# A kernel of stacked cross-attention layers on one core: the 128x128 transposes of the attention probabilities as 32x32 squares on VectorE and a move through DRAM

## What was changed

The step "turn" of the four attention blocks leaves TensorE. VectorE transposes each of the 4 x 4 squares of 32x32 of a head within its band of 32 partitions, from one tile to another. The queue of SyncE stores the tile of 256 KB in DRAM, and a new step "land" loads it back with the squares exchanged between the bands. Each piece of that load is a row of 128 elements. So that such rows are whole, the keys are put into another order before the scores (key 4k + b stands at place 32b + k), which the copies that write the keys, the masks and the reading of the values' moving operand follow; the value rows stay where they are. The two rings of four tiles become one set of eight, from which a unit takes three at different times (exponentials, turned squares, landed tile), with the tile's number behind the stroke in ORDER. ORDER is drawn up anew: other interleaving, other banks, and of the PSUM copies that stay, 14 fewer go to VectorE in all (kv, q, rT, nT, values taken together). SyncE's other transfers (weights of block "three", next inputs, rows of the experts, results) get steps of their own in the order ("again", "next", "fetch", "stow", "out").

```diff
-RING = 4
+TILES = 8
...
-soft.one:03 xn.fuse:20 q.one:10s/6 kv.one:23s/5 q.one:11s/2 inv.one:00 soft.one:01 scores.one:10/13 inv.one:03
-values.one:00s/4 inv.one:13 values.one:01s/7 soft.one:10 inv.one:10 turn.one:12s/6 turn.one:11v/5 turn.one:13s/0
...
+inv.one:02 turn.one:01/2 kv.one:20s/0 turn.one:03/3 scores.one:10/31 turn.one:02/4 scores.one:11/24 land.one:03/5
+soft.one:13/3 inv.one:11 inv.one:10 land.one:01/4 soft.one:12/1 values.one:01s/0 land.one:00/2 inv.one:13
...
@@ -346,11 +369,11 @@
                 return bin_xnT[s][:].unsqueeze(2)
             return xnT[s][:, :, 0:nv, :]
-        probs = [sb(f"probs{i}", [P, GROUP, P]) for i in range(RING)]
-        probsT = [sb(f"probsT{i}", [P, GROUP, P]) for i in range(RING)]
-        gate_bias = probsT[3][:, 0:2, :].rearrange("p g n -> p (g n)")
+        probs = [sb(f"probs{i}", [P, GROUP, P]) for i in range(TILES)]
+        turned_out = nc.dram_tensor("turned_out", (BATCH * len(PAIRED) * UNITS, P, GROUP * P), F32).ap()
+        gate_bias = probs[TILES - 1][:, 0:2, :].rearrange("p g n -> p (g n)")
         masks_in = vals[2][:, 0:P + 32]
         causal_f = masks_in[:, 0:P]
         positions = vals[2][:, 2 * P:3 * P].bitcast(I32)
...
@@ -367,12 +390,20 @@
         names = ("fuse",) + PAIRED
         unit_no, turn_no, block_no, inv_no, shared_no, norm_no, xn_no, roped_no, gu_no, masked_no = {}, {}, {}, {}, {}, {}, {}, {}, {}, {}
+        tile, tile_before, last_on, stored_no, landed_no = {}, {}, {}, {}, {}
         def units_at_once(block):
             return UNITS if block in ("self", "cross") else 2
+        def occupy(step, b):
+            tile[step], tile_before[step] = b, last_on.get(b)
+            last_on[b] = step
         for kind, block, q, i in STEPS:
             banks = BANKS[kind, block, q, i]
+            if kind in ("soft", "turn", "land"):
+                occupy((kind, block, q, i), banks[-1])
             if kind == "scores":
                 if block == "fuse":
                     scores.plan(banks[0], (block, q, 0))
...
@@ -408,25 +443,30 @@
                     gu_no[q, i] = len(gu_no)
             if (kind, block) in STATISTICS:
                 norm_no[STATISTICS[kind, block], q] = len(norm_no)
         first = {}
         for step in STEPS:
             first.setdefault(step[:2], step)
-        place = {step: n for n, step in enumerate(STEPS)}
-        unit_at = {n: unit for unit, n in unit_no.items()}
-        def turn_before(unit):
-            n = unit_no[unit]
-            if n < RING:
-                return None
-            before = unit_at[n - RING]
-            block, q, u = unit
-            filled = ("scores", block, q, u // units_at_once(block))
-            return ("turn", *before) if place[("turn", *before)] > place[filled] else None
+        def wait_free(eng, step):
+            b, before = tile[step], tile_before[step]
+            if before is None:
+                if b == TILES - 1:
+                    eng.wait_ge(s_bias, 6)
+                return
+            kind, block, q, i = before
+            if kind == "soft" and block == "fuse":
+                attended.wait_full(eng, ("turn", block, q, i))
+            elif kind == "soft":
+                eng.wait_ge(s_turned, turn_no[block, q, i] + 1)
+            elif kind == "turn" and block == "fuse":
+                attended.wait_full(eng, ("values", block, q, i))
+            elif kind == "turn":
+                eng.wait_ge(s_turned_out[b], 16 * stored_no[block, q, i])
+            else:
+                attended.wait_full(eng, ("values", block, q, i // 2 if block in WIDE else 0))
         moments = sb("moments", [P, NORMS, 6])
         mean_var = sb("mean_var", [P, NORMS, 2])
...
@@ -509,15 +552,15 @@
             if kind == "turn":
                 attended.wait_full(eng, key)
-                n = (1 if block == "fuse" else GROUP) * P
-                attended.empty(scaled(probsT[turn_no[block, q, i] % RING][:].rearrange("p g n -> p (g n)")[:, 0:n],
-                                      attended.bank(key)[:, 0:n]), key)
+                wait_free(eng, key)
+                attended.empty(scaled(probs[tile[key]][:, 0, :], attended.bank(key)[:, 0:P]), key)
                 return
             products.wait_full(eng, key)
             bank = products.bank(key)
             if kind == "kv" and i % 2 == 0:
-                ins = scaled(keys[s][:, (i // 2) * 512:(i // 2 + 1) * 512], bank[:])
+                ins = scaled(keys[s][:, (i // 2) * 512:(i // 2 + 1) * 512].rearrange("p (t b k) -> p t b k", t=4, b=4),
+                             bank[:].rearrange("p (t k b) -> p t b k", t=4, b=4))
             elif kind == "kv":
                 ins = scaled(vals[s][:, (i // 2) * 512:(i // 2 + 1) * 512], bank[:])
             elif kind == "rT":
...
@@ -590,32 +633,41 @@
             for kind, block, q, i in STEPS:
                 key = (kind, block, q, i)
+                if kind == "turn" and block != "fuse":
+                    n, b = turn_no[block, q, i], tile[key]
+                    sp.wait_ge(s_turned, n + 1)
+                    sp.dma_start(turned_out[n], probs[b][:].rearrange("p g n -> p (g n)")).then_inc(s_turned_out[b], 16)
+                if kind == "land":
+                    n, b, source = turn_no[block, q, i], tile[key], tile["turn", block, q, i]
+                    sp.wait_ge(s_turned_out[source], 16 * stored_no[block, q, i])
+                    wait_free(sp, key)
+                    sp.dma_start(probs[b][:], turned_out[n].rearrange("(a k) (b r) -> (k b) a r", a=4, b=4)).then_inc(s_landed[b], 16)
...
@@ -766,29 +818,20 @@
                     for e in range(many):
                         scores.filled(last[e], pair[e])
-                elif kind == "turn":
+                elif kind == "turn" and block == "fuse":
                     key = ("turn", block, q, i)
                     if ("turn", block, q, i) == first["turn", "fuse"]:
                         pe.wait_ge(s_table, 16)
                     attended.wait_before(pe, key)
-                    if block in WIDE:
-                        pe.wait_ge(s_shared, shared_no[block, q, i] + 1)
-                    elif block == "self":
-                        pe.wait_ge(s_masked, masked_no[block, q, i] + 1)
-                    else:
-                        scores.wait_emptied(pe, (block, q, i))
-                    b = unit_no[block, q, i] % RING
-                    for j in range(1 if block == "fuse" else GROUP):
-                        last = nc.tensor.transpose(attended.bank(key)[:, j * P:(j + 1) * P], probs[b][:, j, :], ident[:])
-                    attended.filled(last, key)
+                    scores.wait_emptied(pe, (block, q, i))
+                    attended.filled(nc.tensor.transpose(attended.bank(key)[:, 0:P], probs[tile["soft", block, q, i]][:, 0, :], ident[:]), key)
                 elif kind == "values" and block == "fuse":
                     key = ("values", block, q, i)
                     attended.wait_before(pe, key)
                     attended.wait_copied(pe, ("turn", block, q, i))
-                    b = turn_no[block, q, i] % RING
-                    attended.filled(mm(attended.bank(key)[:, 0:D], probsT[b][:, 0, :], mem[s], start=True, stop=True), key)
+                    attended.filled(mm(attended.bank(key)[:, 0:D], probs[tile["turn", block, q, i]][:, 0, :], mem[s], start=True, stop=True), key)
                 elif kind == "values":
...
@@ -796,14 +839,17 @@
                     attended.wait_before(pe, key)
                     bank = attended.bank(key)
                     units = range(2 * i, 2 * i + 2) if block in ("one", "three") else range(UNITS)
-                    attended.wait_copied(pe, *[("turn", block, q, u) for u in units])
-                    turned = [probsT[turn_no[block, q, u] % RING] for u in units]
+                    turned = []
+                    for u in units:
+                        b = tile["land", block, q, u]
+                        pe.wait_ge(s_landed[b], 16 * landed_no[block, q, u])
+                        turned.append(probs[b][:].rearrange("p a (g n) -> p g a n", g=GROUP))
                     if block in ("one", "three"):
                         copied(("kv", block, q, 2 * i + 1))
                         for t in range(4):
                             for e in range(2):
                                 c = (8 * i + 2 * t + e) * 64
-                                last = mm(bank[64 * e:64 * e + 64, t * P:(t + 1) * P], vals[s][:, c:c + 64], turned[e][:, t, :],
+                                last = mm(bank[64 * e:64 * e + 64, t * P:(t + 1) * P], vals[s][:, c:c + 64], turned[e][:, t, :, :],
                                           start=True, stop=True)
                     else:
                         copied(("qkv", block, q, 1) if block == "self" else ("ckv", block, q, 1))
...
@@ -1122,7 +1166,7 @@
                     link(nc.vector.tensor_scalar(tmp_pos[:, 1, :], tmp_pos[:, 0, :], 0.0, float(P - 1), ALU.max, ALU.min))
```

(111 more changed lines are left out.)

234 lines of the change are left out of this document (96 added, 138 removed).

## The computation

```python
sim = jnp.einsum('bhid,bhjd->bhij', q, k)
sim = jnp.where(media_mask[:, None, None, :], sim, neg_inf)
attn = jax.nn.softmax(sim, axis=-1)
out = jnp.einsum('bhij,bhjd->bhid', attn, v)
...
p = jax.nn.softmax(scores.astype(jnp.float32), axis=-1).astype(q.dtype)
return jnp.einsum('bhqk,bhkd->bhqd', p, v)
```

## Baseline

| | |
|---|---|
| median of 3 executions | 659.57 us (659.01 to 659.85) |
| profiled execution, its own time | 659.39 us |
| profiled execution, span | 657.6 us |
| granted TensorE clock | 1.00 of full speed |
| TensorE, VectorE, ScalarE, GpSimd busy | 98%, 64%, 65%, 19% of the span |
| moved by DMA | 47.18 MB, 16197 packets |

### One profiled run, no edit

One profiled execution on the slowest core, in us unless ns is written; L12 is line 12 of the kernel. 1 busy time (PEld: TensorE's weight loads), 2 busy tenths in 40 slices (PEclk: granted clock), 3 DMA queues, 4 the chain that ended last, 5 costly groups with the idle time before them and its releaser, 6 DMA issues.

```text
span 657.6 us, 14252 instructions
## 1 busy us (share of the span) xinstructions
PE 644.4 (98%) x5292; PEld 548.7 (83%) x5292; DVE 418.8 (64%) x1035; ACT 429.0 (65%) x1469; POOL 125.4 (19%) x168
## 2 busy tenths in 40 slices
PE   7899999999999999999999999999999999999998
PEld 5788968677889778678989789789998998989897
DVE  1786488888775577887763578657654364635630
ACT  4477747797673878788684377657865563774941
POOL 3132300001330300001330000124213031222410
DMA  8970000000000000002623643530322000000000
GB/s 287 411 285 2 1 0 2 16 26 25 11 1 1 2 1 17 9 17 57 238 72 117 238 153 119 206 121 23 132 89 73 1 25 25 2 16 18 1 1 25
DMA packets 16197, 47.18 MB, mean 72 GB/s; under 512 B 2049, under 2 KB 11265, under 8 KB 13569
## 3 DMA queue, kind: packets, MB, share of 16 engines
q1 hardware_dynamic: 13056, 31.75, 13.5%
q10 hardware_dynamic: 2304, 12.42, 5.2%
q0 software_dynamic: 768, 2.10, 1.0%
HBM read 41.54 MB, written 4.72 MB: 70 GB/s over the span
## 4 chain that ended last, share of the span: by engine, by line
PE 79%; ACT 11%; DVE 6%; DMA 2%; SPq 1%; issue 1%; POOL 1%; DVEq 0%; ACTq 0%
PE psum L948 17%; PE psum L885 15%; ACT probs L1014 7%; PE psum L959 7%; PE psum L783 6%; PE psum L898 6%; PE psum L968 4%; PE psum L752 4%; PE psum L806 3%; PE psum L863 3%; PE psum L860 3%; PE psum L873 2%; PE psum L814 2%; PE psum L850 2%; DMA vals<-in_causal_rope 2%; PE psum L759 1%
## 5 line engine op out<-in xcount | busy, mean ns | idle before, releaser
L1014 ACT ACTIVATE probs<-probs,minus_max 128x128 f32<-128x128 f32 x384 | 148.8, 392 | 32.8 <-DVE minus_max L1179 32.7
L674 POOL TENSOR_TENSOR rstd<-var_eps,minus_half 128x1 f32<-128x1 f32 x66 | 37.6, 570 | 348.5 <-DVE var_eps L1093 348.5
L681 POOL TENSOR_TENSOR probs<-probs,inv_total 128x512 f32<-128x512 f32 x64 | 66.1, 1041 | 109.0 <-DVE inv_total L1188 108.9
L783 PE MATMUL psum<-table,probs 128*128 128x128 f32 x520 | 72.5, 274 | 1.0 <-ACT probs L1014 0.7
L1014 ACT ACTIVATION_READ_ACCUMULATOR probs<-probs,minus_max 128x1 f32 x384 | 73.0, 190 | 0.0
L783 PEld LDWEIGHTS psum<-table,probs 128*128 128x128 f32 x520 | 59.5, 141 | 12.7 <-issue 10.3
L1179 DVE TENSOR_REDUCE minus_max<-probs 128x4 f32<-128x512 f32 x96 | 65.9, 686 | 3.3
L493 ACT ACTIVATE probsT<-psum 128x512 f32<-128x512 f32 (+1 forms) x95 | 52.3, 588 | 21.3 <-PE psum L783 19.9
L885 PEld LDWEIGHTS psum<-xnT,w_q 128*128 128x128 f32 x512 | 59.6, 192 | 3.0 <-issue 2.4
L885 PE MATMUL psum<-xnT,w_q 128*128 128x128 f32 x512 | 61.3, 275 | 0.1
L885 PE MATMUL psum<-xnT,w_ff 128*128 128x128 f32 x512 | 60.8, 276 | 0.0
(11 more groups left out here) (182 smaller groups left out, 1128.0 us busy)
## 6 DMA issues: line engine op xcount, KB each, us to landing
expert_gu<-in_expert_gu ACTq DMA_DIRECT2D x8, 1408.0 KB, 6.1
expert_down<-in_expert_down SPq DMA_DIRECT2D x10, 768.0 KB, 4.2
expert_gu<-in_expert_gu SPq DMA_DIRECT2D x2, 1408.0 KB, 16.1
w_ff<-in_one SPq DMA_DIRECT2D x2, 1024.0 KB, 14.8
w_ff<-in_three SPq DMA_DIRECT2D x2, 1024.0 KB, 6.0
bin_x<-rows_in SPq DMA_DIRECT2D x10, 128.0 KB, 2.3
rows_out<-bin_x SPq DMA_DIRECT2D x10, 128.0 KB, 1.7
w_kv<-in_one_kv SPq DMA_DIRECT2D x1, 1024.0 KB, 7.8
```

What stands on the lines that cost most here:

```text
L674: nc.gpsimd.tensor_tensor(rstd[:, n:n + 1], var_eps[:, n:n + 1], minus_half[:], ALU.pow).then_inc(s_rstd, 1)
L681: nc.gpsimd.tensor_tensor(unit[:], unit[:], inv_total[:, b, h:h + GROUP].unsqueeze(2).to_broadcast([P, GROUP, P]), ALU.mult).then_inc(s_sh ...
L783: last = nc.tensor.transpose(attended.bank(key)[:, j * P:(j + 1) * P], probs[b][:, j, :], ident[:])
L1014: last = nc.scalar.activation(unit[:, j, :], unit[:, j, :], ACT.Exp, bias=minus_max[:, b, h + j:h + j + 1], accum_out=total[:, b, h + j:h ...
```

## Timing with the edit

Change in run time: +7.1%.

The changed kernel takes 706.41 us (median of four, 701.71 to 711.96) against 659.71 us before (median of four runs beside it). The ratio is 1.071, 95% interval 1.0653 to 1.0766: it is slower by 7%. The profiled execution took 701.71 us with a span of 699.9 us and a mean granted clock of 0.966.

The account below looks back on a forecast made before the run. The prediction took the kernel as bound by TensorE, busy 644.4 of 657.6 us. It summed 659.6 - 71.4 (transposes) + 13 (VectorE and tile supply) + 5 (start and end) + 2 (weight loads) = 608 us, range 590 to 638.

Parts of the forecast that it names:

- Take 71.4 us off TensorE, since it is busy 98%: Attention blocks: 512 transposes leave TensorE's own instruction list, the one path that can be shortened, for 71.4 us less.
- TensorE hides a round trip of 5 to 7 us: VectorE's square to landed tile takes 5 to 7 us, hidden behind other batch elements while eight tiles last.
- an assumed 681: Each added VectorE transpose of 128x512 costs 681 ns, like a masked addition of that size; 87 us in all.
- 13 us on the stage from 120 to 180 us and its like: At 120 to 180 and 240 to 300 us, VectorE and tile supply become the limit, giving back 13 us.
- 5 us for the round trip at the start and the end of the kernel: At start and end nothing hides the round trip; the longer chain gives back 5 us.
- 2 us on weight loads queued ahead of landings: Weight loads queued ahead of landings give back 2 us.
- The other side: Landings in 512-byte pieces take 10 us or more, eight tiles limit: about 680 us with tail; slower given 0.09.
- A chance of 0.09: Whole kernel: the chance given to the changed kernel being slower, against 0.9 for faster by over 0.2%.

## Looking back

### Why the forecast of a gain was wrong

**The main cause of the measured outcome.** The kernel became 47 us slower because moving the probabilities through DRAM cost 60 us, 40 of them only because weights were loaded at the same time, while everything else in the change (512 transposes off TensorE, 128 on VectorE, the new order) gained only 12. The runs put it together:

| run | us | step |
|---|---|---|
| kernel before, beside these runs | 658.9 | |
| changed, nothing moved, values multiplied with a constant tile | 646.65 | -12.3: transposes off TensorE and on VectorE, new order |
| changed, moves as they are, weight loads of the main loop left out | 666.13 | +19.5: moves by themselves |
| changed | 706.41 | +40.3: the same moves beside the weight loads |

The second step takes the weight loads as free where nothing else is moved; no run left out both.

**"Take 71.4 us off TensorE, since it is busy 98%."** This step failed, and it was the largest term: with nothing moved, the kernel gained 12.3 us. In the profile of that run TensorE was 41.0 us less busy than before and 27.1 us more idle. So in part the price was too high. It was the group's busy time, 0.139 us each, while in a run of transposes of the kernel before each further one added less. Here are two groups from the timeline of its TensorE (start, length, count):

```profile
137.21 1.15 PE L783 MATMUL psum<-table,probs 128*128 128x128 f32 x8
...
145.76 2.06 PE L783 MATMUL psum<-table,probs 128*128 128x128 f32 x16
```

Eight more took 0.91 us, 0.11 each, so 512 are worth some 58 us by this estimate. A clock of 0.989 over that run, in place of 1.00, adds at most 7 us to the 41.0. The rest is that a busy share of 98% does not say how far behind the other chains are. With 384 of the 512 transposes left out and nothing else changed, the old kernel went from 658.9 to 650.3 us: 8.6 us, for 53 by busy time. TensorE's share of the chain that ended last fell from 79% to 62%, VectorE's and ScalarE's together rose from 17% to 31%. With the exponentials made light as well, the same 384 were worth 15.1 us (653.9 to 638.8 us). So the softmax on ScalarE and the steps of VectorE, in one fixed order with three batch elements in flight, were close behind TensorE's list. The warning stood in the profile before: 17% of the chain already ran through ScalarE (11%) and VectorE (6%), with pieces of exponentials as long as this one:

```profile
132.34 6.28 ACT probs L1014 x32
```

Theirs was the gain to bound first.

**"TensorE hides a round trip of 5 to 7 us."** The round trip was sized right, 2.1 + 3.5 us at the median, and VectorE's transpose too, 696 ns for an assumed 681. Unit by unit, from the end of VectorE's transpose to the landed tile, the trace has 6.8 us at the median and 8.6 or more in a quarter of the units. It was not hidden: with the weight loads of the main loop left out the moves still cost 19.5 us. In that run the four-unit values step of the blocks "self" and "cross", which needs four landed tiles at once, waited 13.8 us in ten waits (total, times, longest):

```profile
PE psum L862 <- DMA probs<-turned_out: 13.8, 10, 4.5
```

The forecast had put 13 us on the stage from 120 to 180 us and its like, as VectorE's limit. The place was right: with nothing moved TensorE was busy 51.1 us of 60 there and VectorE 54.5. With the moves TensorE was busy 46.5 us. So VectorE's limit is seen, and the round trip takes 4.6 us more on top of it. The forecast had 5 us for the round trip at the start and the end of the kernel, and nothing for it in such stages.

**"2 us on weight loads queued ahead of landings."** This term measured 40 us. Between 300 and 540 us the kernel loads eight times 1408 KB of expert weights on ScalarE's queue and further weights on SyncE's. Before the change TensorE waited for no transfer of that time. After it five landings took 8.4 to 12.3 us in place of 3.5, and a store 7.0 in place of 2.1, and TensorE stood still behind each. With these loads cut to one partition, no landing between 300 and 540 us took more than 5.2 us, and TensorE waited 7.8 us for landings in that time in place of 38.7.

It was not mainly that weights were queued ahead of the landings, as the forecast had it, but that they moved beside them on another queue. Of the five landings, three had no weight load ahead of them on their own queue. The other two had one, of 768 and 1024 KB, besides that on ScalarE's. Only the store, with 768 KB of weights and three moves ahead of it and no weights on ScalarE's queue, was slow in the forecast's way. The DMA records show the sharing: from 407 to 408 us, without the weights, the landings' queue moved 599 packets; between 409 and 412 us it moved 71, beside 90 packets of 11264 bytes of weights. By the Trainium skill (DMA: Bandwidth & Descriptors, "Queues, rings and completion order") each DMA engine goes round its queues and switches at packet boundaries, where a packet is typically 9 to 17 descriptors. The near equal counts agree with the taking of turns. The records are of single pieces of 512 and 11264 bytes, though, so turns of about one piece each are what this trace shows, not of 9 to 17.

A queue with 512-byte pieces got 4% of the engines' time in this way, and with 2048-byte pieces 19%. The longer pieces alone were worth 15.8 us (690.6 us), so the small pieces are at most some 40% of this term; part of the 15.8 may also come from the landings outside the weight loads. The bytes that have to pass in the meantime are the likely rest, which no run shows by itself.

Some of the 40 us is TensorE's clock. In these windows of the changed kernel (window, length, busy time of TensorE's matmuls and weight loads, VectorE, ScalarE and GpSimd, then clock, DMA share, GB/s) it falls after TensorE had nothing to do, and stays at 0.50 (1.2 of 2.4 GHz) when work resumes:

```profile
410.00:413.00 3.00, 0.77 (x16) 0.36 (x8) 2.64 (x6) 1.56 (x3) 0.00 (x0) 1.00 1.00 357
413.00:416.00 3.00, 0.00 (x0) 0.00 (x0) 1.39 (x3) 2.86 (x15) 0.00 (x0) 0.80 1.05 383
416.00:419.00 3.00, 0.00 (x0) 0.00 (x0) 0.00 (x0) 0.33 (x2) 0.00 (x0) 0.50 0.96 347
419.00:422.00 3.00, 2.58 (x34) 2.14 (x35) 1.96 (x4) 0.54 (x3) 0.00 (x0) 0.50 1.04 436
422.00:425.00 3.00, 3.00 (x9) 2.37 (x8) 1.12 (x2) 2.90 (x15) 0.00 (x0) 0.50 0.99 418
```

What that costs is seen in the 24 matmuls of an expert that began in the last two windows and ended three microseconds behind them. First the changed kernel's line on the chain, then that of the same 24 at full clock in the kernel before:

```profile
421.35 7.24 PE psum L1014 x24
```

```profile
414.35 5.18 PE psum L968 x24
```

The mean clock was 0.956 to 0.966 in the four executions of the changed kernel and 0.982 to 0.990 in the four without the late loads. Lost clock times span is 28 us of work on average for the first and 10 for the second, so the clock is at most some 18 of the 40 us; less, since TensorE was idle for part of the slow time.

**The other side.** The prediction named slow landings in 512-byte pieces as the strongest way to be slower: every landing 10 us or more, eight tiles running out, 680 us. The suspect was the right one and the size too small, but the mechanism was another. Landings stayed at 3.5 us at the median, and single ones of up to 12.3 us on the chain did the harm. Tiles running out is seen, but small: VectorE waited 12.1 us in four waits for a store that held a tile. A chance of 0.09 was too small for a change that puts a transfer into a chain where almost none was.

Open are three things. How much of the 12 us belongs to the new order and how much to the transposes was not separated. How much of the 40 us comes from weights on ScalarE's queue and how much from those on SyncE's own was not either. And whether weight loads issued at other times or in smaller parts would give back the 40 us was not tried.

### What to carry to other kernels

An engine at 98% is worth relieving only by as much as the next chains are behind it. Leave the work out in one run, before building its replacement: here the run with three quarters of the transposes left out said 9 us, where their busy time said 53. A transfer that is put between two computing steps shares the DMA engines with every prefetch that was free until then, so look for the large loads in the same stage and count what they do to its tail, not its median.

### What the runs showed of the hardware

- VectorE transposed the 32x32 squares of a 128x512 float32 tile in 696 ns at the mean of 128 (662 to 714), about as dear as its masked addition of that size (681 ns before), although it read and wrote the tile in runs of 32 elements.
- Two DMA queues with work at once had 90 and 71 packets served in 3 us, and 74 and 77 in another run, whatever the packets' sizes (11264 and 512 bytes, 11264 and mostly 2048 bytes).
- A store of 256 KB in 2048-byte rows landed in 2.1 us and its return in 512-byte rows in 3.5 us; in 2048-byte rows the return took 3.3 us.
- A wait of 8.7 us of TensorE took the granted clock from 1.00 to 0.50, and it was still 0.50 in the three microseconds before 425 us, 5.6 us after work resumed at 419.4 us.
